# First graph layer: source tiles by quarters, block transposes on VectorE, addend by GpSimd, two outer products there

### What is the reference?

```python
def _L0_gnn_ref(h, adj_bias, W, a):
    Wh = (h @ W).reshape(n, H, D)
    e = leaky_relu(e_i[:, None, :] + e_j[None, :, :], 0.2)     # e_i, e_j: Wh times a
    mask = (adj_bias == 0.0)[:, :, None]
    e = jnp.where(mask, -jnp.inf, e + adj_bias[:, :, None])
    alpha = softmax(e, axis=1)
    return elu(einsum('ijh,jhd->ihd', alpha, Wh).reshape(n, H * D))
x = layernorm(x + _L0_gnn_ref(x, adj, W, a))
x = layernorm(x + _L1_gnn_ref(x, adj, H_v))
```

### Which lines change?

The sources of a 128-row tile are now 32 from each quarter of the nodes, so x is loaded and `a_dram` is written in that order. The adjacency comes in windows in which a partition holds destinations modulo 32 of one quarter of the sources. VectorE finds zeros, GpSimd adds the addend, VectorE transposes 32x32 blocks of two steps' worth into PSUM, and ScalarE takes the exponential there in place. TensorE's transposes and the second read with its row maxima are gone; one bound for all rows is used and raised once per block from the sums that the exponentials leave. GpSimd makes two of the four outer products, ScalarE two.

```diff
+HA = 2
@@ project: x in quarters
+                    for q in range(parts):
+                        rows = P // parts
+                        sp.dma_start(X[q * rows:(q + 1) * rows, k, :, :],
+                                     x[bass.ds((u * U + k * XB) * rows + q * QW, XB * rows), :].rearrange("(t p) d -> p t d", p=rows)
+                                     ).then_inc(x_loaded[k], 16)
@@ fast_layer0, loads
-        gT = [ctx.enter_context(nc.psum_tensor(f"l0_gT{i}", [P, SUP], F32)) for i in range(RING)]
+        gT = [ctx.enter_context(nc.psum_tensor(f"l0_gT{i}", [P, 2, SUP], F32)) for i in range(2)]
-                load_adj_group(sp, R, adj, (s + g // NGR) * SUP, g)
+                load_window(sp, R, adj, (s + k // NW) * SUP, k % NW, R.loaded0)
-                    if h == H - 1:
+                    if h >= HA:
                         gate(sp, at_pool, s * T, sp_passed)
@@ VectorE
+            def turn(s, g):
+                need(dve, hidden, s * PAIRS + (g + 1))
+                need(dve, w_made, s * T + 2 * (g - 1))
+                dve.transpose(gT[g % 2][:, :, :].rearrange("p h (b i) -> p b h i", b=WB),
+                              win[:, g // WP % RING, :, g % WP * 64:(g % WP + 1) * 64].rearrange("p b (h i) -> p b h i", h=2)
+                              ).then_inc(turned, 1)
             def weigh(s, c):
-                need(dve, gt_made, s * T + (c + 1))
+                need(dve, exp_made, s * PAIRS + (c // 2 + 1))
...
+                dve.tensor_scalar(hide[:, g % 2, :, :], win[:, g // WP % RING, :, g % WP * 64:(g % WP + 1) * 64], 0.0, HIDDEN,
                                   ALU.is_equal, ALU.mult).then_inc(hide_made, 1)
-            def row_max(s, m):
-                dve.reduce_max(mx_part[:, m:m + 1], mx_in[:, m % 2, :], AX.X).then_inc(mx_read, 1)
+            def take_top(s):
+                need(dve, exp_made, s * PAIRS + TOP_AT + 1)
+                dve.reduce_max(top[:, :], F.sums[:, :], AX.X).then_inc(top_made, 1)
@@ GpSimd
+                for h in range(HA, H):
+                    last = pool.tensor_scalar(W[:, c % RING, h, :], ab[:, h, :], F.t[:, c, h:h + 1], 0.0, ALU.mult, ALU.add)
+                last.then_inc(at_pool, 1)
+            def mask(s, g):
+                need(pool, hide_made, s * PAIRS + (g + 1))
+                part = win[:, g // WP % RING, :, g % WP * 64:(g % WP + 1) * 64]
+                pool.tensor_tensor(out=part, in0=part, in1=hide[:, g % 2, :, :], op=ALU.add).then_inc(hidden, 1)
@@ ScalarE
-                for h in range(H - 1):
+                for h in range(HA):
+            def exponentiate(s, g):
+                need(act, turned, s * PAIRS + (g + 1))
+                act.activation(gT[g % 2][:, :, :], gT[g % 2][:, :, :], ACT.Exp, bias=nm[:, 0:1], scale=1.0,
+                               accum_out=F.sums[:, g:g + 1]).then_inc(exp_made, 1)
+            def raise_max(s):
+                need(act, grown_made, s + 1)
+                act.activation(log_grown[:, :], grown[:, :], ACT.Ln)
+                act.activation(nm[:, :], log_grown[:, :], ACT.Identity, bias=nm[:, 0:1], scale=-1.0)
@@ TensorE
-            def turn(s, c):
-                for it in range(IT):
-                    last = pe.transpose(gT[c % RING][:, it * P:(it + 1) * P],
-                                        G[:, c // CG % RING, it, (c % CG) * P:(c % CG + 1) * P], sh.ident[:, :])
-                last.then_inc(gt_made, 1)
```

More of the change, by code:

```diff
@@ L112, in project @@
 def project(nc, sh, V, x, path, adj=None, first_max=None):
+    parts = 1 if adj is None else Q
     U = 8
@@ L537, in gate, with load_window @@
         need(eng, sem, value)
[L540 to L547, removed]
+def load_window(sp, R, adj, row, w, loaded):
     for q in range(Q):
@@ L577, in _ @@
         def _(dve):
-            dve.tensor_reduce(part_max[:, :], sh.E[:, :, H:2 * H].rearrange("p t h -> p h t"), AX.X, ALU.max).then_inc(part_made, 1)
+            dve.tensor_reduce(part_max[:, 0:H], sh.E[:, :, H:2 * H].rearrange("p t h -> p h t"), AX.X, ALU.max)
+            dve.tensor_reduce(part_max[:, H:H + 1], F.first_max[:, :, :].rearrange("p u t -> p (u t)"), AX.X, ALU.max)
+            dve.drain().then_inc(part_made, 1)
             dve.wait_ge(emax_made, 1)
-            over = emax[:, :].unsqueeze(1).to_broadcast([P, T, H])
+            dve.tensor_scalar(F.nm[:, :], emax[:, H:H + 1], 0.0, -1.0, ALU.max, ALU.mult)
+            over = emax[:, 0:H].unsqueeze(1).to_broadcast([P, T, H])
             dve.tensor_tensor(out=F.t[:, :, :], in0=sh.E[:, :, H:2 * H], in1=over, op=ALU.subtract)
@@ L609, in _ @@
         def _(sp):
-            load_adj_group(sp, R, adj, 0, 0)
+            load_window(sp, R, adj, 0, 0, R.loaded0)
             sp.wait_ge(rows_copied, 1)
-            sp.dma_start(sh.a_dram.rearrange("h (t p) -> t h p", p=P), rows[:, :, :]).then_inc(rows_stored, 16)
-            sp.wait_ge(rows_stored, 16)
+            for h in range(H):
+                sp.dma_start(sh.a_dram[h, :].rearrange("(q t i) -> t q i", q=Q, i=32),
+                             rows[:, h, :].rearrange("t (q i) -> t q i", q=Q)).then_inc(rows_stored, 16)
+            sp.wait_ge(rows_stored, 16 * H)
 class AdjRing:
     def __init__(self, nc, ctx):
-        G = ctx.enter_context(nc.sbuf_tensor("adj_ring", [P, RING * IT * CG * P], F32))
-        self.G = G[:, :].rearrange("p (r t j) -> p r t j", r=RING, t=IT)
+        G = ctx.enter_context(nc.sbuf_tensor("adj_ring", [P, RING * WB * WJ], F32))
         self.win = G[:, :].rearrange("p (r b j) -> p r b j", r=RING, b=WB)
-        self.group_loaded = [ctx.enter_context(nc.semaphore(f"group_loaded{i}")) for i in range(RING)]
-        self.window_loaded = [ctx.enter_context(nc.semaphore(f"window_loaded{i}")) for i in range(RING)]
+        self.loaded0 = [ctx.enter_context(nc.semaphore(f"window_loaded0_{i}")) for i in range(RING)]
+        self.loaded1 = [ctx.enter_context(nc.semaphore(f"window_loaded1_{i}")) for i in range(RING)]
 class Factors:
@@ L643, in sb @@
             return ctx.enter_context(nc.sbuf_tensor("l0_" + name, shape, dt))
-        G, adj_loaded = R.G, R.group_loaded
-        hide = sb("hide", [P, 2, CG * P])
-        mx_in = sb("mx_in", [P, 2, MXQ])
+        win, window_loaded = R.win, R.loaded0
+        nm = F.nm
+        hide = sb("hide", [P, 2, WB, 64])
         ab = sb("ab", [P, H, SUP])
         W = sb("W", [P, RING, H, SUP])
-        mx_part, mx4 = sb("mx_part", [P, NMX]), sb("mx4", [P, IT])
-        nm_next, nm = sb("nm_next", [P, IT]), sb("nm", [P, IT])
+        top, tops, grown, log_grown = sb("top", [P, 1]), sb("tops", [P, P]), sb("grown", [P, 1]), sb("log_grown", [P, 1])
         oT, dT = sb("oT", [P, 2, SUP]), sb("dT", [P, SUP])
@@ L661, in fast_layer0 @@
         back = ctx.enter_context(nc.psum_tensor("l0_back", [P, D + P], F32))
[L663 to L666, removed]
+        hide_made, hidden, turned, exp_made = sem("hide_made"), sem("hidden"), sem("turned"), sem("exp_made")
+        at_act, at_pool, w_made, mm_done = sem("at_act"), sem("at_pool"), sem("w_made"), sem("mm_done")
+        top_made, top_stored, tops_loaded, grown_made = sem("top_made"), sem("top_stored"), sem("tops_loaded"), sem("grown_made")
         ab_loaded = [sem(f"ab_loaded{h}") for h in range(H)]
@@ L679, in fast_layer0 @@
         STEP = 11
[L681 to L685, removed]
+        WP = PAIRS // NW
+        TOP_AT = 15
+        AHEAD = 3
         def when(c, start):
@@ L691, in _, with load, spread_top @@
         def _(sp):
-            def load_group(s, g):
-                gate(sp, gt_made, s * T + CG * (g - RING + 1), sp_passed)
-                load_adj_group(sp, R, adj, (s + g // NGR) * SUP, g)
[L696 to L699, removed]
+            def load(s, k):
+                gate(sp, turned, s * PAIRS + WP * (k - RING + 1), sp_passed)
+                load_window(sp, R, adj, (s + k // NW) * SUP, k % NW, R.loaded0)
+            def spread_top(s):
+                gate(sp, top_made, s + 1, sp_passed)
+                sp.dma_start(sh.top_dram.rearrange("o p -> p o"), top[:, :]).then_inc(top_stored, 16)
+                gate(sp, top_stored, s * 16 + 16, sp_passed)
+                sp.dma_start(tops[:, :], sh.top_dram.to_broadcast([P, P])).then_inc(tops_loaded, 16)
             def load_ab(s):
                 for h in range(H):
-                    if h == H - 1:
+                    if h >= HA:
                         gate(sp, at_pool, s * T, sp_passed)
-                    elif h == H - 2:
+                    elif h == HA - 1:
                         gate(sp, at_act, s * T, sp_passed)
                     else:
-                        gate(sp, ab_used, (s - 1) * (H - 2) + h + 1, sp_passed)
+                        gate(sp, ab_used, (s - 1) * (HA - 1) + h + 1, sp_passed)
                     sp.dma_start(ab[:, h, :], sh.a_dram[h:h + 1, bass.ds(s * SUP, SUP)].to_broadcast([P, SUP])
@@ L721, in body @@
                 for c in range(T):
[L722 to L725, removed]
```

(168 more changed lines are left out.)

44 lines of the change are left out of this document (15 added, 29 removed).

### What does the profiler show before the change?

One profiled execution on the slowest core, in us unless ns is written; L12 is line 12 of the kernel. 1 busy time (PEld: TensorE's weight loads), 2 busy tenths in 40 slices (PEclk: granted clock), 3 DMA queues, 4 the chain that ended last, 5 costly groups with the idle time before them and its releaser, 6 DMA issues. The chain is left out here.

```text
span 5743.0 us, 87810 instructions
## 1 busy us (share of the span) xinstructions
PE 5456.3 (95%) x29264; PEld 2735.3 (48%) x29264; DVE 4651.5 (81%) x3988; ACT 3451.9 (60%) x5003; POOL 2413.2 (42%) x2448
## 2 busy tenths in 40 slices
PE   5899999999999999999999999985999999999998
PEld 4233223232232322322323223324888888888887
DVE  5889889898898898988989889764777777777775
ACT  2667667676676766766767667752444444444443
POOL 1656566565565665655656556550000000000000
PEclk8899999999999999999999999997999999999999
DMA  5544444444444444444444444229988888888883
GB/s 194 190 151 165 149 151 164 151 153 159 151 163 149 147 169 138 173 140 152 163 151 149 164 155 163 89 52 159 184 159 162 164 159 162 165 161 159 162 165 72
DMA packets 476492, 879.51 MB, mean 153 GB/s; under 512 B 24768, under 2 KB 336704, under 8 KB 475968
## 3 DMA queue, kind: packets, MB, share of 16 engines
q1 hardware_dynamic: 475968, 873.07, 57.5%
HBM read 856.03 MB, written 16.91 MB: 152 GB/s over the span
## 5 line engine op out<-in xcount | busy, mean ns | idle before, releaser
L924 ACT ACTIVATE l_W<-l_ab,fac_t 128x512 f32<-128x512 f32 x3072 | 1995.0, 712 | 1079.8 <-PE l_den L1013 1023.9
L761 DVE SCALAR_TENSOR_TENSOR l_W<-l_W,l_gT 128x2048 f32<-128x2048 f32 x1024 | 2325.9, 2278 | 66.9 <-POOL l_W L851 41.4
L1011 PE MATMUL l_acc<-l_W,V 128*64 128x512 f32 x8192 | 2009.1, 612 | 69.4 <-DVE l_W L761 69.2
L1272 PE MATMUL l_acc<-l_x,l_w 128*128 128x257 f32 x8192 | 1782.0, 380 | 66.1 <-DMA l_x<-x_dram 57.3
L1272 PEld LDWEIGHTS l_acc<-l_x,l_w 128*128 128x128 f32 x8192 | 1556.7, 190 | 291.3 <-issue 59.5
L1238 ACT ACTIVATE l_w<-l_at,neg_bound,sq 128x512 f32<-128x512 f32 x1024 | 777.2, 806 | 1009.2 <-PE l_acc L1272 978.4
L851 POOL TENSOR_SCALAR l_W<-l_ab,fac_t 128x512 f32<-128x512 f32 x1024 | 775.1, 757 | 1397.6 <-PE l_den L1013 1269.5
L857 POOL TENSOR_TENSOR adj_ring<-adj_ring,l_hide 128x1024 f32<-128x1024 f32 x512 | 1236.7, 2415 | 5.4 <-DVE l_hide L769 5.4
L1013 PE MATMUL l_den<-l_W,fac_z 128*32 128x512 f32 x8192 | 1094.4, 606 | 0.0
L1176 DVE SCALAR_TENSOR_TENSOR l_w<-l_at,l_w 128x1024 f32<-128x1024 f32 x512 | 623.6, 1218 | 481.6 <-ACT l_w L1238 481.6
L1011 PEld LDWEIGHTS l_acc<-l_W,V 128*64 128x64 f32 x8192 | 500.8, 137 | 842.2 <-issue 751.9
(11 more groups left out here) (93 smaller groups left out, 988.0 us busy)
## 6 DMA issues: line engine op xcount, KB each, us to landing
adj_ring<-in_adj_dram SPq DMA_DIRECT2D x128, 2048.0 KB, 7.8
adj_ring<-in_adj_dram SPq DMA_DIRECT2D x512, 512.0 KB, 9.0
l_mx_in<-in_adj_dram SPq DMA_DIRECT2D x480, 512.0 KB, 3.7
f_first<-in_adj_dram SPq DMA_DIRECT2D x32, 512.0 KB, 4.6
l_ab<-a_dram SPq DMA_DIRECT2D x64, 256.0 KB, 5.2
f_x_in<-in_x_dram SPq DMA_DIRECT2D x16, 512.0 KB, 5.2
E<-in_x_dram SPq DMA_DIRECT2D x64, 128.0 KB, 3.2
x_dram<-l_y SPq DMA_DIRECT2D x64, 128.0 KB, 3.6
```

What stands on the lines that cost most here:

```text
L761: dve.scalar_tensor_tensor(out=w, in0=w, scalar=1.0, in1=gT[c % RING][:, :].unsqueeze(1).to_broadcast([P, H, SUP]), op0=ALU.max, op1=ALU.m ...
L924: last = act.activation(W[:, c % RING, h, :], ab[:, h, :], ACT.Copy, scale=F.t[:, c, h:h + 1])
L1011: pe.matmul(acc[h // 2][half, :], V[:, c, h, :], W[:, c % RING, h, :], start=(c == 0), stop=(c == T - 1))
L1272: mm = pe.matmul(acc[b][it][:, 0:D + 1], w[:, g % RING, h * SUP + it * P:h * SUP + (it + 1) * P], X1[:, c, :], start=(c == 0), stop=(c == ...
```

### How fast was the old version?

| what | value |
|---|---|
| median of 3 runs | 5745.78 us (5744.81 to 5748.1) |
| profiled execution, its own time | 5744.64 us |
| its span | 5743.0 us |
| granted TensorE clock, mean | 0.977 of full speed |
| stretch 150 to 3300 us, inside layer 0: PE busy | 3039.71 us of 3150 |
| the same stretch: DVE, ACT, POOL busy | 2805.45, 2205.26, 1912.12 us |
| bytes moved by DMA, whole span | 879.51 MB, 153 GB/s |

### What was predicted before the run?

VectorE at about 3.25 us a step becomes the bound, GpSimd at 3.11 almost as full; with 0.17 of stalls 3.42, 0.20 less over 1024 steps, about 205 us: 5540 us, 8 times in 10 between 5430 and 5700.

### Did it help?

New time over old: 1.0077, so slower.

The changed kernel takes 5790.76 us (median of 4 runs, 5785.24 to 5793.33) against 5745.3 us for the kernel before on the same chip: ratio 1.0077, 95% interval 1.006 to 1.0095. The profiled execution spans 5791.6 us. One of the four executions of a later variant (TensorE's second loop moved by 15 instructions) took 10763.18 us for a reason that no record shows: its median is of all four, its ratio of the other three.

A forecast was written before the change was run, and what follows sets the result against it.

The forecast's parts named there:

- the start of the sum: First layer before the change: 552 steps took 2000 us, 3.62 us a step, from which the forecast counted its saving.
- TensorE loses its transposes and stops being the bound: First layer: TensorE, busy 3.50 us a step, loses transposes of 0.66 and needs about 2.84.
- VectorE swaps row maxima for block transposes and stays at 3.25 us of work a step: First layer: VectorE loses 0.60 us a step, gains 0.62, stays at about 3.25 and becomes the bound.
- GpSimd is nearly full at 2.95 us a step of work: First layer: a second outer product of 0.754 us brings GpSimd from 2.20 to 2.95, 3.11 with its factor-row wait.
- the strongest way to slower: GpSimd's addition and outer products stretch by a fifth: 3.70 us a step, about 5830 us; chance of slower overall 0.18.
- Stalls of 0.17 us a step: First layer: block-end stalls, layer norm's waits on GpSimd and VectorE's wait for its own last result add 0.17 a step.
- A shorter start and a longer end of the first layer about cancel: First layer, outside its steps: the shorter start and the longer end about cancel; no separate size given.
- The second layer is unchanged: Second layer: the change leaves it as it was, so it adds nothing to the forecast of 5540 us.

### Why the prediction failed

The forecast was 5540 us, 205 us less than before; measured were 5790.76 us, 45 us more. The main cause is an order between two engines: in front of 63 of the 64 layer-norm statistics of the first layer VectorE stands still some 3.5 us, 224.0 us in all, for a residual that GpSimd adds only after the addend for zeros that VectorE has just found. With that residual alone moved two slots forward in GpSimd's program the kernel took 5575.4 us. The second cause lies in the second layer, which the change did not touch and which took 42 us longer.

Forecast and measurement lie 251 us apart. The first layer's step took 3.605 us where 3.42 was forecast, 0.185 us in each of 1024 steps or 189 us; the second layer gives 42; and some 20 come from the start of the sum, 3.62 us a step before the change, read from one stretch, where the whole layer gives 3.600.

- **TensorE loses its transposes and stops being the bound: right.** From 150 to 3300 us it is busy 2671.97 us instead of 3039.71 and waits for VectorE. At 3.605 us a step that is 3.06 us where 2.84 were forecast. Part of the difference is the clock, granted at 0.94 in this stretch instead of 0.98: the product with the values took 639 ns instead of 612. In front of its own products VectorE stood idle only 32.0 us of 2000, so this did not set the pace.
- **VectorE swaps row maxima for block transposes and stays at 3.25 us of work a step: right.** It is busy 2853.90 of 3150 us, 3.27 us a step. The transpose into PSUM costs 1259 ns where 1234 were assumed, and the zero-finding 783 ns where it had cost 717.
- **GpSimd is nearly full at 2.95 us a step of work: right in kind.** It is busy 2478.50 of 3150 us, 2.84 us a step. That it would stretch beside a fuller VectorE, the strongest way to slower, did not happen: the addend takes 2383 ns instead of 2416, an outer product 735 instead of 754. (The 3.70 us a step put on it stretched all of GpSimd's 2.95 us by a fifth; the addend and the outer products that it named are 2.72 of them, which gives 3.65.) It was VectorE's zero-finding that stretched: 154 of 512 took over 800 ns, the longest 2812, against a median of 669, and each of these ended 0.54 to 0.55 us after the GpSimd instruction that was running when it began. The Trainium skill, page "GPSIMD Engine Reference", section "1. Specifications", says that GpSimd's SBUF interfaces are shared with VectorE, with contention for VectorE instructions in a 2-port mode or with two SBUF inputs. The trace shows contention in that one VectorE instruction; in which mode it runs, no run here shows. With one of the two outer products given to ScalarE, 29 were over 800 ns, which is 40 us less, the wait at the statistics fell by 20 us, and the kernel took 5729.65 us. So GpSimd's load costs something, but the wait at the statistics mostly stays.
- **Stalls of 0.17 us a step, for a block's end, layer norm's waits on GpSimd and VectorE's wait for its own result: the step that failed.** VectorE's idle time is 3.605 less 3.27, 0.34 us a step, and the layer-norm wait alone is 224.0 us over 1024 steps, 0.22. The forecast named the waits of layer norm on GpSimd but lumped them with two others. Before, they came to 108.5 us beside a TensorE that was busy 3039.71 of 3150 us; to foresee what they would cost under a full VectorE, the order of the two programs around each statistics had to be followed. With the residual two slots earlier the wait fell to 13.7 us and a step took 3.397 us: the 3.42 of the forecast belongs to that order, not to the one that was built.
- **A shorter start and a longer end of the first layer about cancel: the sum is right.** Neither moved much: the first `weigh` began at 168.5 us instead of 166.1, and from the start of the last one to the second layer's first product it took 79.4 us instead of 80.7.
- **The second layer is unchanged: wrong by 42 us.** Its instructions are the same, but it took 1832.9 us instead of 1790.5. TensorE stands still 6 us at each of five jumps back of its loop and runs at 0.50 of its clock for some us after each. With only the second layer's window loads asked for 3.5 us later the pauses shrank to 0.3 us in all and the layer to 1791.3 us, the kernel to 5747.15 us. So the pauses come from where a window's transfer lies against the jump. That TensorE's code packet waits behind the window's packets is read from their times and not shown directly: 4396.4 us, inside a window's packets, with the pause; 4387.8 us, in the gap between two windows, without. It is alike at all five jumps, where the packet begins 2.6 to 3.0 us into the pause; when it was asked for, no record shows. The Trainium skill, page "Runtime: NRT & Kernel Launch", section "Instruction fetch mechanics", says that a taken branch to code that is not at hand forces a fetch before execution goes on. The trace agrees where the code packet comes after the jump, with 6.08 us of idle time that no semaphore explains; where it begins ahead of the jump, at 4387.8 us for a jump at 4390.2, 0.34 us are left.
- **What had shielded the kernel before.** There ScalarE stood still 5.78 us shortly ahead of the jump, VectorE followed 4.92 us, and the window was asked for only at 4384.78 us, after TensorE's code packet at 4384.2 us. An 8,192-byte packet of another instruction queue begins at 4378.5 us, late in ScalarE's pause, and ScalarE goes on 1.5 us after its end; it is so at all five jumps, so ScalarE was likely fetching code itself. TensorE ran on meanwhile. After the change no such packet comes at that place and the load comes earlier against the jump. Why was not tried; a shift of TensorE's loop by 15 instructions changed nothing (5786.68 us).

With the earlier residual and the later window loads together the kernel took 5531.49 us, 0.9626 of the kernel before: the sum of engine work was sound, and both misses were matters of when, not of how much. That this lies within 9 us of the forecast is in part luck: the forecast started 0.02 us a step too high.

### What carries over to other kernels?

When a change moves the bound to an engine that until then had slack, go through every wait that this slack was hiding, and follow in both programs what stands between the release and the wait; a wait of 3.5 us behind another engine's 2.4 us instruction needs no new work to become the price of the change. A stage that the diff does not touch can still move by its phase: look at the first and last time of each stage, and at idle time with no semaphore where a loop jumps back.

### What did the runs show of the hardware?

- In the second layer a 16,384-byte packet, by its rhythm TensorE's code, came about every 28 us while TensorE ran, without idle time; the jump back cost some 6.1 us when its packet fell into the packets of a 2 MB window load and less than 0.4 us when it fell between two.
- VectorE's zero-finding (128x1024 float32, from SBUF to SBUF, median 669 ns) took up to 2812 ns when an instruction of GpSimd was running at its start: 154 of 512 took over 800 ns and ended 0.54 to 0.55 us after that instruction. GpSimd's own instructions did not stretch (addend 2383 ns, 2416 before).
- When TensorE started again after 6 us of standing still it was granted 0.50 of its clock for at least 4 us, and 1.00 from 4408 us on, 8 us after the start.
- A block transpose of 128x1024 float32 costs VectorE 1259 ns into PSUM and 1234 ns into SBUF.
- ScalarE's exponential of 128x1024 in PSUM takes 1087 ns, and the sum that it leaves costs a further 193 ns each time.
